# Edge passes of a three-layer GCN kernel: ScalarE issues the stores of its gelu rows, and the sync queue issues loads only

## The chip, the cores and the metric

The kernel runs on one core of a Trainium2 chip, as one launch. The metric is the device time of one execution in microseconds. All engines of the core take part: TensorE (PE), VectorE (DVE), ScalarE (ACT), GpSimd (POOL) and SyncE (SP), which computes nothing and issues DMAs. The kernel is written with explicit semaphores: each engine has its own list of instructions, which it goes through in order, and waits where the list says so.

## The reference

```
x: (50000, 256) f32;  src, dst: (25000,) int32, dst sorted
def _gcn_layer(x, src, dst, norm, W, b, n):        # src, dst with one self edge per node appended
    h = x @ W
    msg = h[src] * norm[:, None]
    return segment_sum(msg, dst, n) + b
g = _layernorm(x)
g = gelu(_gcn_layer(g, ..., W1, b1)); g = gelu(_gcn_layer(g, ..., W2, b2))
x = x + _gcn_layer(g, ..., W3, b3)
h = _layernorm(x)
weights = h @ wr + br                               # router: one weight per row
sel = top_k(weights, 25000)[:24999]
y = (gelu(h[sel] @ w1 + b1) @ w2 + b2) * weights[sel]
x = x + h + scatter(y at sel)
```

Most nodes have no incoming edge but their own, so their three layers need no gather. The others are recomputed in the edge passes.

## The kernel before, in words

The program is a row of phases with a barrier between them: the check that the edges are sorted, the node phase (up to about 1370 us of the profiled execution), the edge phase (about 1377 to 2540 us), the search for the selected rows beside the scatter of the edge results, and the FFN on the selected rows. The change touches the edge phase alone.

The edge phase works on ET = 196 tiles of 128 edges, with 256 floats per edge, in three passes, one for each layer ("first pass" is layer 0). A pass needs the whole result of the one before: its gathers start when all stores of the pass before have landed. A tile t of the first two passes goes like this:

- SP loads dst_row[t] (64 KB, the tile's 128 destinations copied to every partition, first pass only, load_row, L971) and own[t] (128 KB, the rows of the destinations themselves, load_own, L977). Both rings have seven buffers: load_row waits until VectorE has used tile t-7 (same_done), load_own until VectorE has summed tile t-7 (tot_done).
- POOL gathers the source rows msg[t] with an indirect DMA (L1015, ring of four: it waits for sum_done of tile t-4). In the first pass POOL also computes, once in four tiles, the scales of the destinations' layernorm (L1020, L1025).
- VectorE makes the matrix same[t] from dst_row[t] (make_same, L1163, first pass only), adds what the tile before carries over (carry, L1175), adds own after TensorE's sum (add_own, L1190) and splits off the low part (low_tile, L1198).
- TensorE sums with same[t] (L1063), turns the result (L1073) and multiplies it with the weights (L1087 for the bias, L394 to L396).
- ScalarE normalises own[t] (normalise_own, L1135, first pass only), rounds the turned tile to the high part (high_tile, L1105) and writes gelu of the product to eo[t % 4] (gelu_tile, L1113, eo_done). gelu_tile waits for E_ST of its slot, that is for the landing of the store of tile t-4, and for the product (pz_done).
- SP stores eo[t % 4] to the rows of the next layer (store_tile, L983) and waits for eo_done of the tile first.

The order on each engine is software-pipelined: `plain` and `turning` (a loop unrolled 28 times) go through "visits" i = 0, 1, 2, ..., and in each visit every stage of the list handles tile i minus its lag.

```
SP, before:   (load_row, 0), (load_own, 0), (store_tile, 6)
ScalarE:      (normalise_own, 0), (high_tile, 1), (gelu_tile, 2)
VectorE:      (make_same, 0), (carry, 1), (add_own, 2), (low_tile, 3)
TensorE:      (sum_tile, 0), (turn_tile, 1), (multiply_tile, 2)
```

So in SP's list the store of tile i-6 stands between the loads of tile i and those of tile i+1. The third pass has no gelu and no store of eo; there SP loads x into the same buffers.

Of the kernel before, what the change touches and what calls it, by code (L numbers as in the profile page):

```python
# [13 lines left out]
RING = 4  # L14
# [19 lines left out]
def plain(first, last, count, stages, unroll):  # L34

    for i in range(first, last):
        for body, lag, *more in stages:
            if 0 <= i - lag < count + sum(more):
                body(At(0, i - lag, unroll))  # L40

def turning(eng, first, last, stages, unroll):

    with eng.Fori(first // unroll, last // unroll) as group:
        for off in range(unroll):
            for body, lag, *_ in stages:
                body(At(group, off - lag, unroll))
# [20 lines left out]
def gnn_ffn(nc, x, src, dst, W1, b1, W2, b2, W3, b3, wr, br, w1, fb1, w2, fb2, out):  # L69
# [4 lines left out]
    ET = -(-E // P)  # L74
# [9 lines left out]
    U = 28  # L84
# [6 lines left out]
    with ExitStack() as ctx:  # L91
# [12 lines left out]
        def sems(name, n=RING):  # L104
            return [sem(f"{name}{i}") for i in range(n)]
# [84 lines left out]
        with phase() as block:  # L190
            @block.sync
            def _(sp):
                def line(a, n):
                    return a.rearrange("(o n) -> o n", o=1)[:, 0:n]

                sp.dma_start(e_dst[0:EP, :], dst.rearrange("(p c) -> p c", c=EC)).then_inc(u_ld, 16)
                sp.wait_ge(u_set, 1)

                sp.dma_start(e_next[0:EP - 1, :], dst[1:E - EC + 1].rearrange("(p c) -> p c", c=EC)).then_inc(u_ld, 16)
                sp.dma_start(e_next[EP - 1:EP, 0:EC - 1], line(dst[E - EC + 1:E], EC - 1)).then_inc(u_ld, 16)  # L200
                sp.dma_start(e_src[0:EP, :], src.rearrange("(p c) -> p c", c=EC)).then_inc(u_ld, 16)
                sp.dma_start(edge_dst.rearrange("(p c) -> p c", c=EC), dst.rearrange("(p c) -> p c", c=EC)).then_inc(u_copy, 16)
                sp.dma_start(edge_src.rearrange("(p c) -> p c", c=EC), src.rearrange("(p c) -> p c", c=EC)).then_inc(u_copy, 16)
                sp.wait_ge(u_copy, 32)
                sp.wait_ge(u_ready, 1)
                unsorted = sp.value_load(unsorted_i[0:1, 0:1], min_val=0, max_val=1)
                with sp.If(unsorted > 0):
                    with sp.Fori(0, E // CHUNK) as b:

                        sp.wait_ge(o_used, b + 1)  # L210
                        sp.dma_start(other_i[:, :], dst.rearrange("(b f) -> b f", f=CHUNK)[b].rearrange("(o f) -> o f", o=1)
                                     .to_broadcast([P, CHUNK])).then_inc(o_ld, 16)
# [91 lines left out]
        def ring(name, shape, dt=F32):  # L304
            return rings.enter_context(nc.sbuf_tensor(name, shape, dt))
# [612 lines left out]
        eo = ring("eo", [P, RING, D])  # L918
# [16 lines left out]
        M_LD, XE_LD, E_ST, OUT_ST = (sems(k) for k in ("m_ld", "xe_ld", "e_st", "oute_st"))  # L935
# [3 lines left out]
        ext3 = [None] + [r[EXT:ROWS, :].rearrange("(t p) d -> t p d", p=P) for r in rows[1:]]  # L939
# [5 lines left out]
        def total(layer, v):  # L945

            return v.n + layer * ET
# [5 lines left out]
        def visits(eng, stages, last):  # L953

            for layer in range(2):
                plain(0, U, ET, stages(layer), U)
                turning(eng, U, ET, stages(layer), U)
                plain(ET, ET + last, ET, stages(layer), U)
# [7 lines left out]
        with phase() as block:  # L966
            @block.sync
            def _(sp):
                def load_row(v):
                    at_least(sp, same_done, v.n - 6)  # L970
                    sp.dma_start(dst_row[:, v.at(7), :],  # L971
                                 turned_dst[v.n].rearrange("(o e) -> o e", o=1).to_broadcast([P, P])).then_inc(DR_LD[v.at(7)], 16)

                def load_own(layer):
                    def stage(v):
                        at_least(sp, tot_done, total(layer, v) - 6)
                        sp.dma_start(own[:, v.at(7), :], (ext3[layer] if layer else x_dst3)[v.n]).then_inc(O_LD[v.at(7)], 16)  # L977
                    return stage

                def store_tile(layer):  # L980
                    def stage(v):
                        sp.wait_ge(eo_done, total(layer, v) + 1)
                        sp.dma_start(ext3[layer + 1][v.n], eo[:, v.at(RING), :]).then_inc(E_ST[v.at(RING)], 16)  # L983
                    return stage

                def load_x(v):
                    alone(sp, x2e_done, v.n - RING + 1)
                    sp.dma_start(xe[:, v.at(RING), :], x_dst3[v.n]).then_inc(XE_LD[v.at(RING)], 16)

                def store_edge(v):  # L990
                    sp.wait_ge(fin3_done, v.n + 1)
                    sp.dma_start(edge_out3[v.n], x2[:, v.at(U), :]).then_inc(OUT_ST[v.at(RING)], 16)

                for layer in range(2):
                    for s in range(RING):
                        at_least(sp, E_ST[s], 16 * layer * ROUNDS)
                    stages = [*([] if layer else [(load_row, 0)]), (load_own(layer), 0), (store_tile(layer), 6)]
                    plain(0, U, ET, stages, U)
                    turning(sp, U, ET, stages, U)
                    plain(ET, ET + 6, ET, stages, U)  # L1000
                for s in range(RING):
                    sp.wait_ge(E_ST[s], 32 * ROUNDS)
                last_visit(sp, [(load_own(2), 0), (load_x, 3), (store_edge, 22)], 22)
                for s in range(RING):
                    sp.wait_ge(OUT_ST[s], 16 * ROUNDS)
# [90 lines left out]
            @block.scalar  # L1096
            def _(act):
                nc.scalar.preload_act_table(ACT.Gelu_apprx_tanh)

                def high_tile(layer):  # L1100
                    def stage(v):
                        n = total(layer, v)
                        act.wait_ge(et_done, n + 1)
                        at_least(act, pz_done, n - 1)
                        nc.scalar.activation(et_hi[:, v.at(2), :, :].rearrange("p k c -> p (k c)"), pE[v.at(2)][:, 0:D],  # L1105
                                             ACT.Copy).then_inc(eh_done, 1)
                    return stage

                def gelu_tile(layer):
                    def stage(v):  # L1110
                        at_least(act, E_ST[v.at(RING)], 16 * rounds(layer, v))
                        act.wait_ge(pz_done, total(layer, v) + 1)
                        nc.scalar.activation(eo[:, v.at(RING), :], pZ[v.at(2)][:, 0:D], ACT.Gelu_apprx_tanh).then_inc(eo_done, 1)  # L1113
                    return stage

                def spread_tile(v):

                    alone(act, sq3_done, v.n - 1)
                    alone(act, mean3_done, v.turn(4) + 1)
                    nc.scalar.activation(junk_a[:, v.at(2), :], x2[:, v.at(U), :], ACT.Square,  # L1120
                                         bias=minus_mean[:, bass.ds(v.n, 1)],
                                         accum_out=square_e[:, bass.ds(v.n, 1)]).then_inc(sq3_done, 1)

                def finish_tile(v):

                    act.wait_ge(dot3_done, v.n + 1)
                    alone(act, sc3_done, v.turn(4) + 1)
                    nc.scalar.activation(x2[:, v.at(U), :], x2[:, v.at(U), :], ACT.Identity, bias=shift_e[:, bass.ds(v.n, 1)],
                                         scale=one_e[:, bass.ds(v.n, 1)]).then_inc(fin3_done, 1)

                def normalise_own(v):

                    alone(act, O_LD[v.at(7)], 16 * (v.turn(7) + 1))
                    alone(act, scd_done, v.turn(4) + 1)
                    nc.scalar.activation(own[:, v.at(7), :], own[:, v.at(7), :], ACT.Identity,  # L1135
                                         bias=shift_d[:, bass.ds(v.n, 1)], scale=rs_d[:, bass.ds(v.n, 1)]).then_inc(on_done, 1)

                visits(act, lambda layer: [*([] if layer else [(normalise_own, 0)]), (high_tile(layer), 1), (gelu_tile(layer), 2)], 2)
                last_visit(act, [(high_tile(2), 1), (spread_tile, 8), (finish_tile, 19)], 19)

            @block.vector
# [714 lines left out]
```

## Time and profile before

| what | value |
|---|---|
| time, median of 3 runs | 4070.44 us (4068.85 to 4072.03) |
| time of the profiled execution | 4084.46 us |
| its span on the core | 4082.6 us |
| PE busy | 3489.8 us (85%) |
| VectorE busy | 2850.9 us (70%) |
| ScalarE busy | 2249.7 us (55%) |
| POOL busy | 2591.5 us (63%) |
| DMA | 683.94 MB, mean 168 GB/s |
| granted TensorE clock, mean | 0.941 of full speed |

Busy times are sums over the whole span, and matmuls overlap, so a share of 85% doesn't say that TensorE is the bound in a given pass. The waits before an instruction name what ended them. The DMA share is the mean busy share of the core's 16 DMA engines. DMAs started by SP travel in the hardware queue q1, those of POOL in q0; ScalarE's have a queue of their own, q10, which carries 0.05 MB in this kernel. An issue row of SP (SPq) is the time that the issuing takes, not the transfer.

### The profile page before, as it was taken

What the parts mean: (1) busy time and instruction counts of PE and PEld (TensorE: products, weight loads), DVE (VectorE), ACT (ScalarE), POOL (GpSimd) and SP (SyncE); (2) the same over time, 40 slices, a digit from 0 to 9 for tenths busy, and PEclk for the clock granted to TensorE, in tenths of its full rate; (3) what the DMA queues carried; (4) which work ended last, traced back from release to release, by engine and by line L of the source; (5) the groups of instructions that cost most, each with busy time, mean ns of one, the idle gap of its engine ahead of it and who ended that gap; (6) DMA issues with size and microseconds to landing.
All of it is one profiled execution on the core that took longest, in us unless ns stands there. A gap on an engine that the chain in (4) does not pass through costs nothing. (4 is left out here: it accounts for less than half of the span.)

```text
span 4082.6 us, 90481 instructions
## 1 busy us (share of the span) xinstructions
PE 3489.8 (85%) x24452; PEld 3196.2 (78%) x24452; DVE 2850.9 (70%) x8852; ACT 2249.7 (55%) x4527; POOL 2591.5 (63%) x2712
## 2 busy tenths in 40 slices
PE   4999999999999677779989887001999999999998
PEld 3998999999999566668877775001999999999997
DVE  3888999999888676667769998673445445445444
ACT  2677677677777455554446666000555555555554
POOL 4886677777878665555556665776555555555555
PEclk8999999999999899999999999555999999999999
DMA  5987888888665477768878887553111111111110
GB/s 96 178 231 230 275 278 287 273 285 273 213 207 200 150 215 215 210 201 248 243 231 241 262 256 240 170 180 115 44 45 42 50 43 43 50 42 45 47 31 16
DMA packets 525256, 683.94 MB, mean 168 GB/s; under 512 B 100772, under 2 KB 355899, under 8 KB 524767
## 3 DMA queue, kind: packets, MB, share of 16 engines
q1 hardware_dynamic: 427058, 506.24, 40.7%
q0 software_dynamic: 93456, 173.60, 15.1%
q8 instruction: 154, 2.52, 0.3%
q14 instruction: 188, 1.53, 0.1%
q10 hardware_dynamic: 4400, 0.05, 0.1%
HBM read 328.59 MB, written 363.29 MB: 169 GB/s over the span
## 5 line engine op out<-in xcount | busy, mean ns | idle before, releaser
L1799 DVE TENSOR_TENSOR hid_lo<-hid,hid_hi 128x512 fp32r<-128x512 f32 x416 | 287.6, 691 | 586.1 <-ACT hid_hi L1760 586.1
L396 PE MATMUL bank<-w_hi,xt_lo 128*128 128x256 f32 x2352 | 663.8, 282 | 0.0
L395 PE MATMUL bank<-w_lo,xt_hi 128*128 128x256 f32 x2352 | 662.6, 282 | 0.0
L394 PE MATMUL bank<-w_hi,xt_hi 128*128 128x256 f32 x2352 | 662.5, 282 | 0.0
L1756 ACT ACTIVATE hid<-bank,fb_col 128x512 f32<-128x512 f32 x416 | 287.0, 690 | 553.2 <-PE bank L1697 553.2
L1015 POOL DMA_INDIRECT msg<-rows,got_src x392 | 394.5, 1006 | 285.3 <-PE bank L1063 243.6
L1063 PE MATMUL bank<-msg,same 128*128 128x256 f32 x1176 | 382.8, 408 | 157.0 <-DVE msg L1175 118.7
L1711 PE MATMUL bank<-f_hi,hid_hi 128*128 128x256 f32 x1664 | 473.2, 284 | 0.0
L1714 PE MATMUL bank<-f_lo,hid_hi 128*128 128x256 f32 x1664 | 470.9, 283 | 0.0
L1713 PE MATMUL bank<-f_hi,hid_lo 128*128 128x256 f32 x1664 | 470.6, 283 | 0.0
L395 PEld LDWEIGHTS bank<-w_lo,xt_hi 128*128 128x128 f32 x2352 | 446.5, 190 | 26.4
L637 ACT ACTIVATE xt_hi<-bank 128x512 fp32r<-128x512 f32 x588 | 310.1, 599 | 278.0 <-PE bank L589 278.0
L1653 POOL DMA_INDIRECT out_dram<-y,put_i x208 | 207.3, 997 | 385.7 <-DVE y L1811 339.9
L394 PEld LDWEIGHTS bank<-w_hi,xt_hi 128*128 128x128 f32 x2352 | 447.8, 190 | 0.0
L396 PEld LDWEIGHTS bank<-w_hi,xt_lo 128*128 128x128 f32 x2352 | 446.6, 190 | 0.0
L746 DVE TENSOR_TENSOR xt_lo<-bank,xt_hi 128x512 fp32r<-128x512 f32 x588 | 368.9, 681 | 48.0 <-ACT xt_hi L637 44.7
L1105 ACT ACTIVATE et_hi<-bank 128x256 fp32r<-128x256 f32 x588 | 224.7, 382 | 306.2 <-PE bank L1073 304.6
L1175 DVE SCALAR_TENSOR_TENSOR msg<-bank,carry_by,msg 128x256 f32<-128x256 f32 x585 | 280.4, 479 | 128.1 <-PE bank L1063 62.8
L394 PE MATMUL bank<-w_hi,et_hi 128*128 128x256 f32 x1176 | 333.0, 283 | 0.0
L396 PE MATMUL bank<-w_hi,et_lo 128*128 128x256 f32 x1176 | 332.8, 283 | 0.0
L395 PE MATMUL bank<-w_lo,et_hi 128*128 128x256 f32 x1176 | 332.7, 283 | 0.0
L1695 PE MATMUL bank<-fx_hi,f_hi 128*128 128x512 f32 x832 | 330.4, 397 | 2.6 <-DVE wq L1794 2.6
(290 smaller groups left out, 10634.2 us busy)
## 6 DMA issues: line engine op xcount, KB each, us to landing
rows<-hid SPq DMA_DIRECT2D x392, 256.0 KB
rows<-n SPq DMA_DIRECT2D x196, 256.0 KB
rows<-eo SPq DMA_DIRECT2D x392, 128.0 KB
own<-rows SPq DMA_DIRECT2D x392, 128.0 KB
xin<-in_x_dram SPq DMA_DIRECT2D x195, 256.0 KB, 3.2
out_dram<-xin SPq DMA_DIRECT2D x195, 256.0 KB, 4.2
x_dst<-xd SPq DMA_DIRECT2D x98, 256.0 KB
own<-x_dst SPq DMA_DIRECT2D x196, 128.0 KB
```

What stands on the lines that cost most here:

```text
L394: nc.tensor.matmul(out_ps, hi(k), whi(k), start=False, stop=False, skip_group_check=True)
L395: nc.tensor.matmul(out_ps, hi(k), wlo(k), start=False, stop=False, skip_group_check=True)
L396: last = nc.tensor.matmul(out_ps, lo(k), whi(k), start=False, stop=(k == KC - 1), skip_group_check=True)
L637: nc.scalar.activation(xt_hi[:, l, v.at(2), :, :].rearrange("p k c -> p (k c)"), pT[l][:, :], ACT.Copy).then_inc(xh_done[l], 1)
L746: v_.tensor_tensor(xt_lo[:, l, v.at(2), :, :].rearrange("p k c -> p (k c)"), pT[l][:, :], xt_hi[:, l, v.at(2), :, :].rearrange("p k c -> p ...
L1015: g.indirect_dma_start(out=msg[:, t % RING, :], out_offset=None, in_=rows[layer], in_offset=bass.IndirectOffsetOnAxis(ap=ids, axis=0)).the ...
L1063: t_.matmul(pS[v.at(2)][:, 0:D], same[:, v.n, :], msg[:, v.at(RING), :], start=True, stop=True).then_inc(sum_done, 1)
L1695: t_.matmul(pA[f % 2][:, :], f1_hi[:, i, u], fx_hi[:, k, i, :], start=(i == 0), stop=False)
L1711: t_.matmul(y_ps, hid_hi[:, s, rr], f2_hi[:, f, :], start=(f == 0 and r % 2 == 0), stop=False, skip_group_check=True)
L1713: t_.matmul(y_ps, hid_lo[:, s, rr], f2_hi[:, f, :], start=False, stop=False, skip_group_check=True)
L1714: last = t_.matmul(y_ps, hid_hi[:, s, rr], f2_lo[:, f, :], start=False, stop=last_f, skip_group_check=True)
L1799: v_.tensor_tensor(hid_lo[:, f % 4, :], hid[:, f % 2, :], hid_hi[:, f % 4, :].bitcast(F32), ALU.subtract).then_inc(hl_done, 1)
```

## The change

store_tile moves from SP's block to ScalarE's. SP's list has no stage with a lag of 6 any more, and so no tail of six visits. ScalarE's list gets the store with a lag of 3 and placed ahead of gelu_tile: in visit i it issues the store of tile i-3, whose gelu was the last thing of the visit before, and then does gelu of tile i-2. The wait for eo_done stays, on ScalarE now, and so does the wait of SP for all stores between the passes. The third pass and all transfers' sizes are the same.

```
@@ SP
-                def store_tile(layer):
-                    def stage(v):
-                        sp.wait_ge(eo_done, total(layer, v) + 1)
-                        sp.dma_start(ext3[layer + 1][v.n], eo[:, v.at(RING), :]).then_inc(E_ST[v.at(RING)], 16)
-                    return stage
...
-                    stages = [*([] if layer else [(load_row, 0)]), (load_own(layer), 0), (store_tile(layer), 6)]
+                    stages = [*([] if layer else [(load_row, 0)]), (load_own(layer), 0)]
                     plain(0, U, ET, stages, U)
                     turning(sp, U, ET, stages, U)
-                    plain(ET, ET + 6, ET, stages, U)
@@ ScalarE
+                def store_tile(layer):
+                    def stage(v):
+                        act.wait_ge(eo_done, total(layer, v) + 1)
+                        nc.scalar.dma_start(ext3[layer + 1][v.n], eo[:, v.at(RING), :]).then_inc(E_ST[v.at(RING)], 16)
+                    return stage
...
-                visits(act, lambda layer: [*([] if layer else [(normalise_own, 0)]), (high_tile(layer), 1), (gelu_tile(layer), 2)], 2)
+                visits(act, lambda layer: [*([] if layer else [(normalise_own, 0)]), (high_tile(layer), 1), (store_tile(layer), 3), (gelu_tile(layer), 2)], 3)
```

```order
L971 ISA [waits u_set]
L971 DMA dst_row<-turned_dst 128x128
L977 ISA [waits u_ready]
L977 DMA own<-x_dst 128x256
L982 REGISTER_ALU
L983 ISA [waits u_rank]
L983 DMA rows<-eo 128x256
L971 ISA [waits u_set]
L971 DMA dst_row<-turned_dst 128x128
```

and after the change:

```order
L971 ISA [waits u_set]
L971 DMA dst_row<-turned_dst 128x128
L977 ISA [waits u_ready]
L977 DMA own<-x_dst 128x256
L54 REGISTER_ALU
L971 ISA [waits u_set]
L971 DMA dst_row<-turned_dst 128x128
```

The store with its wait for gelu is gone from between two tiles' loads.

ScalarE, in the loop of the first pass, before:

```order
L1135 ISA [waits o_done0,s_ids]
L1135 ACTIVATE own<-own,shift_d,rs_d 128x256
L1105 ACTIVATE et_hi<-bank 128x256 [waits o_used,o_ld]
L1113 ACTIVATE eo<-bank 128x256 [waits o_used,dot_done]
L1135 ISA [waits o_done1,s_ids]
L1135 ACTIVATE own<-own,shift_d,rs_d 128x256
```

and after the change (L1134, L1098, L1112 and L1106 are normalise_own, high_tile, store_tile and gelu_tile there):

```order
L1134 ISA [waits o_done1,s_ids]
L1134 ACTIVATE own<-own,shift_d,rs_d 128x256
L1098 ACTIVATE et_hi<-bank 128x256 [waits o_used,o_ld]
L1112 ISA [waits u_rank]
L1112 DMA rows<-eo 128x256
L1106 ACTIVATE eo<-bank 128x256 [waits o_used,dot_done]
L1134 ISA [waits o_done2,s_ids]
L1134 ACTIVATE own<-own,shift_d,rs_d 128x256
```

The store of the tile before stands between the rounding of one tile and the gelu of the next.

## Rows read from the trace of the kernel before

**Rows 1.** Busy time by stretch: the three edge passes, then 100 us of the third.

```profile
core 0: us, PE busy (x) PEld busy (x) DVE busy (x) ACT busy (x) POOL busy (x), PEclk, DMA share, GB/s
1377.20:1807.40 430.20, 332.86 (x2156) 288.18 (x2156) 291.93 (x786) 245.73 (x589) 252.00 (x294) 0.96 0.73 210
1807.40:2134.80 327.40, 300.08 (x2156) 273.20 (x2156) 236.82 (x587) 150.70 (x392) 186.51 (x197) 0.98 0.79 237
2134.80:2540.00 405.20, 354.63 (x2156) 289.15 (x2156) 382.71 (x1565) 264.91 (x775) 259.32 (x244) 0.96 0.84 251
...
2250.00:2350.00 100.00, 89.58 (x548) 72.95 (x548) 97.03 (x400) 68.56 (x199) 67.28 (x64) 0.98 0.89 263
```

**Rows 2.** Inner stretches: make_same in the first pass, gelu_tile in the second (count in brackets).

```profile
1400.00:1800.00 400.00, 66.00 (x186) 0.97 0.74 214
...
1830.00:2120.00 290.00, 69.27 (x180) 1.00 0.82 246
```

**Rows 3.** Waits in the first pass: waiting line, releaser, us in total, times, longest.

```profile
DVE same L1163 <- DMA dst_row<-turned_dst: 113.8, 105, 3.5
...
PE bank L1063 <- DVE msg L1175: 89.8, 88, 3.3
ACT eo L1113 <- PE bank L396: 89.5, 191, 1.2
```

**Rows 4.** Waits of the SP queue in the first pass.

```profile
SPq L983 <- ACT eo L1113: 100.5, 94, 7.3
SPq L977 <- DVE tot L1190: 1.6, 7, 0.5
```

**Rows 5.** Timeline in the first pass: start, us, engine, line, operation, idle before.

```profile
1603.34 0.39 ACT L1113 ACTIVATE eo<-bank 128x256 f32<-128x256 f32 x1 [1.17 <-PE bank L396]
...
1604.00 0.36 SPq L983 DMA_DIRECT2D rows<-eo  x1
...
1604.56 0.33 SPq L971 DMA_DIRECT2D dst_row<-turned_dst  x1
...
1605.08 0.33 SPq L977 DMA_DIRECT2D own<-x_dst  x1
...
1605.59 0.36 SPq L983 DMA_DIRECT2D rows<-eo  x1
...
1606.81 0.60 ACT L1135 ACTIVATE own<-own,shift_d,rs_d 128x256 f32<-128x256 f32 x1
...
1608.25 0.99 SPq L977 DMA_DIRECT2D own<-x_dst  x1
1608.31 0.34 DVE L1163 TENSOR_SCALAR same<-dst_row,turned,norm 128x128 f32 x1 [1.53 <-DMA dst_row<-turned_dst]
...
1611.01 0.38 ACT L1113 ACTIVATE eo<-bank 128x256 f32<-128x256 f32 x1 [0.51 <-PE bank L396]
```

**Rows 6.** Waits in the second pass.

```profile
ACT eo L1113 <- PE bank L396: 99.7, 196, 0.8
...
DVE msg L1175 <- DMA msg<-rows,got_src: 50.7, 30, 10.4
```

**Rows 7.** Timeline of ScalarE and SP in the second pass.

```profile
2001.72 0.39 ACT L1113 ACTIVATE eo<-bank 128x256 f32<-128x256 f32 x1 [0.49 <-PE bank L396]
...
2002.13 0.35 SPq L983 DMA_DIRECT2D rows<-eo  x1
...
2002.31 0.39 ACT L1105 ACTIVATE et_hi<-bank 128x256 fp32r<-128x256 f32 x1 [0.20 <-PE bank L1073]
...
2003.20 0.39 ACT L1113 ACTIVATE eo<-bank 128x256 f32<-128x256 f32 x1 [0.51 <-PE bank L396]
```

**Rows 8.** DMA issues by tile: ScalarE's two of a later phase, SP's dst_row (ns, min/median/max).

```profile
L1370 ACTq DMA_DIRECT2D spill_dram<-spill x2: 367/418/470, 2780.9 to 2781.3; - x2
...
L971 SPq DMA_DIRECT2D dst_row<-turned_dst x196: 331/333/2502, 1376.4 to 1794.3; - x196
```

**Rows 9.** DMA issues of the node phase: KB each, median us from issue to landing.

```profile
out_dram<-xin SPq DMA_DIRECT2D x195, 256.0 KB, 4.2
```

**Rows 10.** DMA queues from 1400 to 1800 us: packets, MB, share of 16 engines' time.

```profile
q1 hardware_dynamic: 80244, 60.96, 51.0%
q0 software_dynamic: 8883, 24.26, 22.8%
```

## The prediction

> **What bounds the kernel now.** I read the busy time by stretch first, to see what each edge pass costs [rows 1]: the first takes 430.2 us, the second 327.4 and the third 405.2, one behind the other, so what a pass loses or gains goes into the total in full. In none of the first two is an engine full: in the first TensorE is busy 333 of 430 us, VectorE 292, POOL 252, ScalarE 246, and the DMA engines 0.73 of it. So something waits. Away from the ends a tile takes 400 us / 186 = 2.15 us in the first pass and 290 / 180 = 1.61 us in the second [rows 2].
>
> The waits say for what [rows 3]. In the first pass VectorE stands 105 times, 113.8 us in all, before make_same until dst_row has landed. TensorE's 89.8 us behind the carry are the same stall one engine on, since carry stands behind make_same in VectorE's list. The rival reading, that the buffers of dst_row come free too late, is excluded by SP's own waits [rows 4]: for VectorE it waits 1.6 us in the pass, for gelu before its store 100.5 us, in 94 of 196 tiles. The load is late because it stands behind a store that waits for gelu.
>
> One turn of that loop can be followed in the timeline [rows 5]. Gelu of a tile t starts at 1603.34; its store is issued at 1604.00, and dst_row of tile t+7 at 1604.56. It lands just before 1608.31, 3.75 us later, after VectorE has stood 1.53 us. Behind that make_same come carry t+6, add t+5 and low part t+4, so gelu t+4 starts at 1611.01. That is four tiles in 7.67 us, of which 3.92 are work and issue and 3.75 the landing. At the mean of 2.15 us the landing would be 4 x 2.15 - 3.92 = 4.7 us (my estimate, if the loop bound every tile). Seven buffers of dst_row thus give a head start of only about four tiles. Where landings are quick, SP itself is the next limit: its three issues start 0.52 to 0.56 us apart, 1.59 us a tile (1604.00 to 1605.59) [rows 5].
>
> In the second pass the loop is harmless, since own is used two visits later and no VectorE wait for it shows. VectorE waits there 50.7 us for gathers [rows 6], which POOL issues after sum_done of four tiles before; the change doesn't touch that.
>
> **The change, part by part.**
>
> *SP loses the store and its wait.* It now waits only for tot_done of seven tiles before, and dst_row of the next tile follows 0.52 us later. Counted in VectorE's visits, add of tile t is in visit t+2 and dst_row of t+8 is needed in visit t+8: six tiles, against four from gelu. At 1.83 us a tile that is 11.0 us, less about 0.9 us (make_same and carry stand ahead of add in its visit), the 0.47 of the add and the two issues, 0.85: some 8.7 us for a landing of 4 to 5. The wait of 113.8 us should be nearly gone. Taken alone, 113.8 us / 196 = 0.58 us a tile would leave 1.57 us.
>
> *What is late next.* The DMA engines. A tile's transfers take 0.74 x 2.15 = 1.59 us of all 16 of them [rows 2], and they are the same after the change. At a share of 1.00 that is 1.59 us a tile. The shares reached elsewhere in this phase are 0.82 in the second pass [rows 2], 0.84 in the third and 0.89 in its best 100 us [rows 1], which give 1.94, 1.89 and 1.79 us. I take 0.87, near the best, because seven tiles of loads can now queue up: 1.59 / 0.87 = 1.83 us. The first pass gains 196 x (2.15 - 1.83) = 63 us. Bounds: 1.59 us a tile is 110 us, 1.94 is 41 us.
>
> *ScalarE gains 392 issues.* The trace has only two DMA issues of ScalarE, 0.37 and 0.47 us [rows 8]; SP's cost 0.36 and the next starts 0.56 later [rows 5]. So 0.4 to 0.56 us a tile. The cover is the slot between high part and gelu: in the second pass ScalarE rounds from 2002.31 for 0.39 us and then stands 0.51 us until the product is there [rows 7]; such idle time before gelu is 89.5 us in the first pass and 99.7 in the second [rows 3, 6], about 0.5 us a tile. If the queue issues while the rounding is still running, nothing shows. If it must wait for the rounding's end, gelu is late by at most 0.56 - 0.51 = 0.05 us, and ScalarE in the first pass needs 0.60 + 0.39 + 0.56 + 0.38 = 1.93 us a tile, which would be the bound and leave 196 x 0.22 = 43 us. No row shows a DMA issue beside an activation of the same engine; I take the hidden one, because the issue is work of the queue and not of the arithmetic, as SP, which has none, issues too; 1.93 us stays as an end.
>
> *The eo buffers.* Before, a store is issued 0.41 us after the start of its gelu, and gelu four tiles on starts 4 x 1.48 = 5.92 us after it, so it may take 5.5 us [rows 7]. Now the store stands behind the next rounding: between 2002.35 and 2002.7 by that row, for the gelu at 2001.72 + 5.92 = 2007.64, so 4.9 to 5.3 us. The nearest landings are the 3.75 above and 4.2 us for a store of 256 KB [rows 9]; no gelu waits for a DMA now. I take zero. If stores took 6 us, three tiles plus 0.5 us would have to hold one: 1.83 us a tile, 43 us more in the second pass and nothing in the first. At the ends of the passes the last store is issued straight after the last gelu, as now: zero. The third pass is unchanged: zero.
>
> *Second pass.* Own is loaded in time before and after; the gathers wait as before. Zero, between 10 us less (stores and own no longer behind each other in q1) and 43 us more.
>
> **Sum.** The profiled execution took 4084.46 us; 4084.46 - 63 = 4021. The median of the runs is 14.0 us below it, and 4070.4 - 63 gives **4007 us**.
>
> **The rivals.** *(a) ScalarE's issue isn't hidden, but short*: 1.93 us a tile in the first pass, nothing in the second: 4070 - 43 = 4027, and with stalls on top 4035 to 4062. For it: ScalarE's list of the first pass is the longest after VectorE's; against: the idle 0.5 us before gelu.
>
> *(b) Nothing is gained*: the landing of dst_row is long because the DMA engines are busy, not because it is issued late, and grows with the head start, as more loads stand in the queue. Then a tile stays at 2.15 us: 4062 to 4078. Against it: a share of 0.74 leaves a quarter of the DMA time unused, and SP waits 100.5 us with free buffers. The Trainium skill speaks for this one (DMA: Bandwidth & Descriptors, Issuing engines are not separate DMA queues): starting DMAs from several engines saves only the time to initiate them, all run on the same 16 DMA engines. By that rule alone the change would give only SP's issue time, which isn't what SP waits for, and the time would be that of this rival. The trace agrees as far as one can see, the shares of q1 and q0, 51.0% and 22.8%, adding up to the 0.74 [rows 10], but the rule says nothing on what a store's wait holds up.
>
> *(c) Slower: the issue on ScalarE is long and blocks it.* Some of SP's issues take far more than 0.33 us: 0.99 at 1608.25 [rows 5], up to 2.5 [rows 8]. If ScalarE's took 1.0 us on average, with no activation meanwhile, a tile would need 0.60 + 0.39 + 0.38 + 1.0 = 2.37 us in the first pass and 0.39 + 0.38 + 1.0 = 1.77 in the second: 43 + 31 us more, 4144. At 0.9 us it is 24 + 12 us, 4106. It decides from 0.78 us in the first pass (2.15 - 1.37) and 0.84 in the second (1.61 - 0.77). Against it: the median of 0.33 [rows 8]. A page of the Trainium skill gives it a reason (Perfetto Trace Analysis, DMA Instruction — HWDGE (DVE, Sync)): the descriptor generator is locked for one sequencer at a time, and the profiled span contains the wait for the lock. The long rows of SP agree in kind; no row here shows two sequencers at that lock.
>
> That the change doesn't do what it says is excluded by the two listings: SP has no store left in the two passes, ScalarE has one in each visit.
>
> **How the numbers follow.** My forecast, 3970 to 4035, gets 0.64. Rival (a) above it gets 0.12, rival (b) 0.10, rival (c) 0.14. A measurement of this kernel can tell about 0.2%, 8 us, from no change: faster is 0.64 + 0.12 = 0.76, same 0.10, slower 0.14. The range goes down to 3968 (the bound of 110 us would be 3960, at a DMA share that no stretch shows) and up to 4068, through rival (a) and the better half of (b); it leaves out the rest of (b), (c) and a little below. The likeliest case alone is 3970 to 4035.
>
> **What would show it.** Right: the wait of make_same for dst_row under 20 us, SP's waits for tot_done in place of those for gelu, a DMA share near 0.87 and a first pass of about 367 us, the second within 10 us of 327, the idle time of ScalarE before gelu still named after TensorE. Wrong: gelu waiting for the landing of rows (eo too few), issue rows of ScalarE of 0.8 us or more, or dst_row still waited for with its issue several tiles earlier. If VectorE then waits for the gathers of the first pass for tens of us, the term of the DMA share was sized by the wrong limit.

## The result and the profile after

| | median us | runs |
|---|---|---|
| before | 4069.64 | 4 (4060.94 to 4072.03) |
| after | 4034.22 | 4 (4033.29 to 4037.35) |
| ratio | 0.9918 | 95% interval 0.9901 to 0.9935 |

The change makes the kernel 35 us faster, 0.8%. The forecast was 63 us, with a range of 3968 to 4068. Its direction and its mechanism hold; its size is 0.56 of what was forecast. The same pair of kernels on another chip gave 0.992 (0.9905 to 0.9934).

The profiled execution took 4037.35 us against 4084.46 before, 47 us less. The one of before lay 14 us above its median, so the traces show a little more gain than the medians. By stretches, the three passes of the edge phase after the change, in the form of [rows 1], and then the inner stretches of the first two:

```profile
1373.50:1753.00 379.50, 324.74 (x2156) 282.93 (x2156) 293.84 (x787) 240.65 (x589) 252.09 (x294) 0.95 0.81 239
1753.00:2083.90 330.90, 306.42 (x2156) 275.89 (x2156) 237.03 (x587) 150.69 (x392) 186.69 (x197) 0.98 0.82 235
2083.90:2489.00 405.10, 356.01 (x2156) 289.85 (x2156) 380.81 (x1552) 260.12 (x761) 258.11 (x242) 0.97 0.84 250
1400.00:1740.00 340.00, 296.28 (x1982) 258.63 (x1980) 267.75 (x721) 220.81 (x541) 230.61 (x269) 0.97 0.83 245
```

The first pass lost 51 us, from 430.2 to 379.5; the second gained 3.5. The third looks the same in these stretches, which end in the work behind it; from its first load of own to its last store of edge_out it went from 411.6 to 416.4 us. In its inner 340 us ScalarE wrote 181 tiles (the row below), 1.88 us a tile against 2.15 [rows 2], and the DMA share rose from 0.74 to 0.83.

```profile
1400.00:1740.00 340.00, 69.56 (x181) 0.97 0.83 245
```

The waits of the first pass, which answer to [rows 3], then those of the SP queue, which answer to [rows 4]:

```profile
ACT eo L1106 <- PE bank L396: 75.8, 181, 1.2
DVE msg L1174 <- DMA msg<-rows,src_i: 45.2, 48, 2.7
...
PE bank L1056 <- DVE msg L1174: 33.0, 40, 2.2
...
ACT own L1134 <- issue: 26.3, 23, 3.8
...
DVE tot L1189 <- ACT own L1134: 21.1, 13, 3.9
```

```profile
SPq L977 <- DVE tot L1189: 152.2, 180, 4.4
```

The wait of make_same for dst_row, 113.8 us before, is now 1.8 us in 3 times:

```profile
who waited for it (us, times):
  DVE same L1162: 1.8, 3
```

Two waits stand in its place. The carry waits 45 us for the gathers (3 before), and VectorE stands 21 us because normalise_own came late on ScalarE. SP now waits for VectorE's buffers, 180 times, as it should: it is ahead.

ScalarE's timeline shows the hidden issue that the prediction could only bound (start, us, operation):

```profile
1601.83 0.60 ACT L1134 ACTIVATE own<-own,shift_d,rs_d 128x256 f32<-128x256 f32 x1
...
1602.28 0.35 ACTq L1112 DMA_DIRECT2D rows<-eo  x1
1602.34 0.36 ACT L1098 ACTIVATE et_hi<-bank 128x256 fp32r<-128x256 f32 x1
```

The issue runs from 1602.28 to 1602.63, while normalise_own runs until 1602.43 and the rounding from 1602.34. In this row ScalarE's queue issues a DMA beside its activations, even ahead of the one that precedes it in the list, and the arithmetic loses nothing. But other rows of the same engine show what moving the store did cost:

```profile
L45 ACTq COMPARE_BRANCH  x1: 45/45/45, 1480.5 to 1480.5; - x1
L45 ACTq FUSED_REGOPS  x1: 64/64/64, 1483.9 to 1483.9; - x1
```

```profile
1484.39 0.60 ACT L1134 ACTIVATE own<-own,shift_d,rs_d 128x256 f32<-128x256 f32 x1 [3.58 <-issue]
...
1537.31 0.60 ACT L1134 ACTIVATE own<-own,shift_d,rs_d 128x256 f32<-128x256 f32 x1 [3.79 <-issue]
...
1591.43 0.60 ACT L1134 ACTIVATE own<-own,shift_d,rs_d 128x256 f32<-128x256 f32 x1 [3.71 <-issue]
```

At the end of each round of its loop (28 tiles) ScalarE's queue branches back at 1480.5 and does the first instruction of the body only at 1483.9. This is so after all five backward branches of the first pass (1484, 1537, 1591, 1645 and 1699 us), each with a second idle spell of 0.7 to 1.3 us one tile later, and in none of the first pass of the kernel before, where the first instruction of the body follows the branch within 0.3 us. In the second pass, whose body is shorter, it is not seen either.

The kernel before had such stands elsewhere, and its trace could have warned. One branch of ScalarE in its node phase, where a round has about 630 instructions and the first of the body comes 4.3 us after the branch:

```profile
L45 ACTq COMPARE_BRANCH  x1: 45/45/45, 583.2 to 583.2; - x1
L45 ACTq FUSED_REGOPS  x1: 50/50/50, 587.5 to 587.5; - x1
```

and the first activation of the body after the branch at 2300.1 in its third pass, where a round has 329; there the first instruction comes 0.2 us after the branch and the second only 4.4 us later:

```profile
2304.78 0.38 ACT L1105 ACTIVATE et_hi<-bank 128x256 fp32r<-128x256 f32 x1 [3.92 <-PE bank L1073]
```

### The profile page after: what moved, and what is told of

It reads as the page before. It is cut to its first block and busy times, and to the rows that moved or that the text cites. A ratio compares the mean times of both kernels' runs of the same rounds, so it can differ in the third digit from the quotient of the medians.

```text
span 4035.5 us, 90609 instructions
## 1 busy us (share of the span) xinstructions
PE 3489.0 (86%) x24452; PEld 3195.1 (79%) x24452; DVE 2854.6 (71%) x8852; ACT 2244.2 (56%) x4527; POOL 2592.1 (64%) x2712
## 5 line engine op out<-in xcount | busy, mean ns | idle before, releaser
L1098 ACT ACTIVATE et_hi<-bank 128x256 fp32r<-128x256 f32 x588 | 223.4, 380 | 254.7 <-PE bank L1066 232.7
```

## The experiments

The experiments ran on four chips. All ratios are against the kernel before on the same chip (median 4056 to 4061 us there), so runs of different chips are best compared by their ratios.

| run | ratio | 95% interval | median us | first pass | second pass |
|---|---|---|---|---|---|
| the change | 0.992 | 0.9905 to 0.9934 | 4027.1 | 383 | 327 |
| store on SP, lag 9 | 0.9851 | 0.9837 to 0.9865 | 3999.3 | 361 | 327 |
| store on SP, lag 7 | 0.9877 | 0.9861 to 0.9894 | 4007.5 | 366 | 317 |
| store on SP, lag 5 | 1.0257 | 1.024 to 1.0274 | 4162.7 | 523 | 318 |
| change, ScalarE without loop | 0.9843 | 0.9828 to 0.9858 | 3996.9 | 361 | 325 |
| before, ScalarE without loop | 1.0005 | 0.9993 to 1.0017 | 4061.2 | 422 | 320 |
| lag 9, two more instructions | 0.9865 | 0.9848 to 0.9881 | 4002.3 | 358 | 326 |
| lag 9, four more instructions | 0.9925 | 0.9906 to 0.9945 | 4027.4 | 385 | 321 |
| before, 7 gather buffers | 0.9957 | 0.9944 to 0.9971 | 4041.3 | 419 | 304 |
| change, 7 gather buffers | 0.9805 | 0.9791 to 0.9819 | 3980.6 | 356 | 304 |
| lag 9, 7 gather buffers | 0.9787 | 0.9774 to 0.98 | 3970.0 | 347 | 305 |
| change, without loop, 7 gather buffers | 0.9707 | 0.9694 to 0.9721 | 3938.9 | 320 | 305 |

The passes are in us of the profiled execution: the first from its first load of own to that of the second, the second from there to the first load of x in the third, which comes 1.8 us after the third's first load of own. With four gather buffers the second pass lies between 317 and 331 us, whatever the edit, and the first pass of kernels that differ in nothing that bears on it between 419 and 431; only differences beyond that are used.

The change itself ran with them:

> The change itself, unaltered, on the chip of the runs beside it, so that they can be compared directly: its ratio to the kernel before should again be 0.990 to 0.9935.

It did, at 0.992.

### Is it the place of the store, or the engine that issues it?

```
-    stages = [..., (load_own(layer), 0), (store_tile(layer), 6)]
+    stages = [..., (load_own(layer), 0), (store_tile(layer), 9)]
...
-    plain(ET, ET + 6, ET, stages, U)
+    plain(ET, ET + 9, ET, stages, U)
```

> Stores stay on SP, in q1, but with a lag of 9 tiles instead of 6, so that gelu is long done when SP comes to the store. Theory 'place' (dst_row was late because it stood behind a store that waited): make_same waits under 20 us for dst_row, first pass 360 to 380 us, total 4010 to 4035 us, as good as the change or better, since ScalarE's loop stays short. Theory 'engine' (the gain comes from ScalarE's own queue or from SP's saved issue time): no gain, 4065 to 4075 us.

60 us faster than before, where the change gained 35 in the first measurement and 29 on the chip of these runs, with ScalarE and its queue untouched. That is 11 us beyond the better end of what I had expected. SP's waits in its first pass:

```profile
SPq L977 <- DVE tot L1190: 20.3, 33, 3.3
SPq L983 <- ACT eo L1113: 11.4, 12, 1.8
```

The waits for gelu fell from 100.5 to 11.4 us, and make_same's for dst_row to 1.9. Theory "place" holds, and "engine" falls as the cause of the change's gain.

### Is the loop of the prediction the right size?

Lags of 5 and 7 take away and add one tile of head start.

> The kernel before with the store on SP at a lag of 5 tiles instead of 6. By the loop of the prediction a head start of four tiles becomes one of three: 3 P = 3.92 + landing, with a landing of 3.75 to 4.7 us, gives 2.56 to 2.87 us a tile against 2.15: first pass 80 to 140 us longer, total 4135 to 4200 us. If the loop were not the bound, the total would stay within 10 us of before.

> The same with a lag of 7: five tiles of head start, 5 P = 3.92 + landing, so 1.53 to 1.72 us a tile from the loop, under the 1.8 us that the run with a lag of 9 reached. The loop should be hardly felt: first pass 360 to 375 us, total 3998 to 4015 us, within 12 us of the run with a lag of 9.

What was waited for before make_same, with lag 5 and then with lag 7:

```profile
  DMA dst_row<-turned_dst: 214.0, 149
```

```profile
  DMA dst_row<-turned_dst: 36.9, 61
```

With lag 5 the first pass took 523 us, some 90 to 100 us more than before, within the 80 to 140 expected, and the total lies within its bounds. With lag 7 the total is 8 us above that of lag 9, again as expected. The loop of 4 P = 3.92 + landing is the bound of the first pass of the kernel before, and one tile more nearly lifts it.

### What are ScalarE's stands of 3.4 us?

```
-    visits(act, lambda layer: [..., (store_tile(layer), 3), (gelu_tile(layer), 2)], 3)
+    for layer in range(2):
+        plain(0, ET + 3, ET, [..., (store_tile(layer), 3), (gelu_tile(layer), 2)], U)
```

> The change, with ScalarE's first two passes written out without a loop. In the trace of the change ScalarE stands 3.4 to 3.8 us after each of the five backward branches of the first pass. Theory 'branch': those stands go, VectorE's 21 us of waits for own with them, total 4012 to 4022 us. Theory 'load' (own landed late and the stand only looks like a branch's): they stay, total 4030 to 4038 us.

> The kernel before, with ScalarE's first two passes written out without a loop: the control of the run above. Theory 'branch', with the shorter loop body free of the stand: 4066 to 4074 us. If code without a loop is faster by itself: 4050 to 4060 us.

The change without the loop reaches 0.9843, 62 us under before and 30 under the change, where I had expected 12 to 22. In the profiles 22 us of the 30 lie in the first pass (383 to 361), where the five stands with the second idle spell of each round are 23 us. The other 8 lie in the third pass, whose code is the same in all these kernels: from the first load of own to the last store of edge_out it takes 416 us in the change, 408.5 with ScalarE's first two passes written out, and 412 in the kernel before. The control shows no gain from straight code as such: its 4061.2 us falls between the two ranges that I had stated, and the ratio of 1.0005 decides. So the stands belong to the loop. Whether its length or the DMAs in it make them, two kernels with lag 9 and padding tell apart; their stores are on SP, so ScalarE's loop has no DMA (range(4) in the second):

```
     def normalise_own(v):
+        for _ in range(2):
+            act.sem_inc(PASSED[0], 1)
```

> The run with the store on SP at a lag of 9, with two more instructions in each visit of ScalarE's first pass, which only count a semaphore up that nobody waits for there, and are done in some 0.02 us each: the loop body grows by 56 instructions, and nothing else changes. Theory 'branch' (the length of the loop body decides whether a backward branch costs 3.4 us): ScalarE stands after the branches again, total 15 to 30 us over the run with a lag of 9. If the stand comes from the DMA issues in the body, or from own's landing: no change, within 5 us.

> As the padded run before, with four instructions more in each visit instead of two. Counted from the traces, a round of ScalarE's loop in the first pass has about 240 instructions in the kernel before, 296 with the padding of two (no stand, 4002 us), 326 in the change (a stand of 3.4 us at each branch), and here 352. Theory 'length' (what matters is whether the body is longer than something between 296 and 326): stands of 3 to 4 us after the five branches, first pass 375 to 385 us, total 4015 to 4030 us. Theory 'DMA in the body' (the stand comes from the DMA issues that only the change has in this loop): no stand, total 3998 to 4006 us.

With two more instructions in each visit nothing happened (4002.3 against 3999.3 us). The expectation of 15 to 30 us more was wrong, because I had not counted how long the change's own body is. (From one branch of the first pass to the next the traces hold 245 instructions in the kernel before, 301 with the padding of two, 329 in the change and 357 with the padding of four; the counts in the expectation are some 5 lower, 3 for the change.) With four, ScalarE's timeline has the stands, after each of the five branches:

```profile
1478.19 0.60 ACT L1137 ACTIVATE own<-own,shift_d,rs_d 128x256 f32<-128x256 f32 x1 [4.25 <-issue]
...
1531.97 0.60 ACT L1137 ACTIVATE own<-own,shift_d,rs_d 128x256 f32<-128x256 f32 x1 [4.08 <-issue]
```

and the run lost 28 us to the one with lag 9 (in the profiles 24 in the first pass, where the stands are 21, and 4 in the third), though the 56 instructions beyond the first 56 take only 0.02 us each. The stand comes with the length of the body, and a DMA that the body issues isn't needed for it.

What the engine waits for is in the traces too: a queue q14 whose packets are of the kind "instruction". Its row for ScalarE's five rounds of the first pass, in the kernel before, in the change, with lag 9 and two more instructions, and with four more:

```profile
q14 instruction: 2, 0.02, 0.0%
...
q14 instruction: 27, 0.22, 0.3%
...
q14 instruction: 2, 0.02, 0.0%
...
q14 instruction: 27, 0.22, 0.2%
```

These are packets of 8 KB. The row doesn't say for which engine they are, but their times do: in the change three follow each of the five branches, 1.4 to 2.1, 4.3 to 5.0 and 6.7 to 7.7 us behind it; in the kernel before, and with a padding of two, none follows any. The two kernels with stands load instructions in every round, and the two without hardly load any. The change without the loop also loads (9 packets in 240 us), but shows no stand: what costs is the return to instructions that have to be loaded again. Length isn't all. In the third pass, where a round has 329 instructions in every kernel, the kernel before stands once behind each branch, 3.0 to 4.3 us ahead of the second instruction of the body; the change stands there for 2.4 to 4.0 us and also 1.9 to 2.5 us ahead of the first, and that is the pass that grew by 5 us. Where the body lies among ScalarE's instructions thus seems to matter as well; no run varied that alone.

### What was late next?

```
-    msg = ring("msg", [P, RING, D])
+    msg = ring("msg", [P, 7, D])
...
-    at_least(pool, sum_done, n - RING + 1)
+    at_least(pool, sum_done, n - 7 + 1)
```

with the same count in the semaphores M_LD and wherever msg is indexed. To make room, junk3, veps3 and one_e of the third pass lie on buffers of the first.

> The change, with seven buffers for the gathered rows instead of four (three small buffers share memory to make room). Theory 'gather latency' (VectorE's 45 and 50 us of waits for gathers are what is late next): both nearly gone, first pass 345 to 360 us, second 295 to 310, total 3980 to 4005 us. Theory 'DMA share' (the 16 engines are the limit at about 0.85): the waits only change their name, total 4025 to 4036 us.

> The kernel before with seven buffers for the gathered rows alone. In its first pass VectorE waits 3 us for gathers and 114 for dst_row, in the second 51 for gathers. Theory 'place': the first pass stays at 425 to 430 us, the second falls to 300 to 308 us as in the change with seven buffers; total 20 to 28 us under before. If the gathers were the hidden bound of the first pass too, that pass would fall below 410 us.

In the kernel before, the deeper ring does nothing measurable for the first pass, which was expected, as its bound is the loop, and cuts the second to 304 us. In the change it cuts both. "Gather latency" holds for both passes of the change. In the first it gains 27 us in the profiles (383 to 356), with the stands still there. The kernel before with seven buffers gained only 15 us by the medians, where I had expected 20 to 28, and its first pass of 419 us lies 6 under the stated range, within what such passes differ by.

> Stores on SP with a lag of 9, and seven buffers for the gathered rows. Theory 'gather latency': first pass 335 to 355 us, second 295 to 305 us, 35 to 50 us under the run with lag 9 alone. Theory 'DMA share' (no stretch goes beyond a share of 0.9): the first pass can't be under 1.59 / 0.9 x 196 + 10 = 356 us, so under 10 us are gained there and 22 in the second pass.

> The change with ScalarE's two passes written out, and seven buffers for the gathered rows. Theory 'branch': 15 to 30 us under the run with the seven buffers and the loop, which still has the five stands. Against the run with lag 9 and seven buffers: theory 'place' says the same within 8 us, theory 'engine' (a second hardware queue helps by itself) says at least 10 us less.

Here both theories of the first run are partly right. With lag 9 the first pass falls to 347 us, under the 356 that a share of 0.9 would allow, though the total gained only 29 us on lag 9 alone, not 35 to 50. With ScalarE as the issuer and no loop the first pass falls to 320, and the total is 31 us under that of lag 9 with seven buffers, and 42 under the change with its loop, where I had said 15 to 30: now the issuing engine does matter. The waits of ScalarE in the first pass with lag 9 and seven gather buffers:

```profile
ACT eo L1114 <- DMA rows<-eo: 51.2, 59, 2.2
...
DVE tot L1191 <- ACT own L1136: 26.7, 45, 1.9
```

and with the change without its loop instead of lag 9:

```profile
ACT eo L1107 <- DMA rows<-eo: 8.1, 8, 1.6
```

With lag 9, gelu waits until the store of four tiles before has landed. SP hardly waits in that run (13.5 us for gelu, 7.2 for VectorE in the pass), so its three issues of 0.52 to 0.56 us, 1.59 us a tile [rows 5], leave it little slack at 1.7 us a tile. In the inner first pass SP starts a store 1.8 us after the end of its gelu (the median), against 0.9 in the run with lag 9 and four gather buffers, and 0.2 where ScalarE issues without a loop. So the stores are issued late. That SP's issue time alone makes them late, and not the lag of 9 with only four eo buffers or the queue shared with the loads, was not tried separately. The last run is also the fastest: 117 us, 2.9%, under the kernel before. Its inner stretch shows how far the DMA engines go:

```profile
1400.00:1660.00 260.00, 257.06 (x1823) 231.85 (x1823) 248.59 (x663) 190.55 (x498) 216.43 (x252) 1.00 0.96 295
```

A DMA share of 0.96 and 295 GB/s, with TensorE busy 0.99 of the stretch and VectorE 0.96: which of the three is the limit there isn't shown.

## Why the prediction was right, and where its size was off

*What bounds the kernel.* Right. One row was misread, without harm to the sum: the 50.7 us of waits for gathers belong to the second and third passes together, and the second alone has 40.3. The wait for dst_row fell from 113.8 to 1.8 us, and the two lags beside 6 moved the time as the loop says.

*SP loses the store.* Right: only the waits for buffers are left on SP.

*What is late next: a DMA share of 0.87, 1.83 us a tile, 63 us.* This term was off. The change reached 1.88 us a tile at a share of 0.83, and by the medians 35 us. Two things are in it. The larger one is a term that the sum held at zero, the next one. The other is that the limit had the wrong name: VectorE waited for gathers, which have four buffers, and with seven the same transfers went at 0.96. My 0.87, read off other stretches, described what a kernel with four gather buffers reaches (0.88 in the change without the loop) and not a limit of the DMA engines. The prediction's last paragraph had named that outcome as its mis-sizing.

*ScalarE gains 392 issues, taken as hidden.* The issue is hidden where the timeline was read, but the term isn't zero. The prediction counted the issues and not the instructions: with address arithmetic, the move and the issue, the stores make the loop body a third longer, 245 to 329 instructions, and each of the five backward branches then costs 3.4 us or more. Without the loop the change measured 62 us, against a forecast of 63, so this term is nearly all of the difference: 30 us by the medians, in the profiles 22 in the first pass and 8 in the third. That the rest fits to a microsecond is partly luck, as its limit had the wrong name. The measured 4034 us also lies at the very edge of the likeliest case, 3970 to 4035, and as near to what rival (a) gave, 4027 to 4062, so the time alone would not have told the two apart; the hidden issue, at least, speaks against (a).

*The eo buffers.* Right in size: gelu waits 2.8 us in 4 times in the whole trace for a store's landing.

*Second pass: zero.* Right, within what single executions differ by anyway (3.5 us here).

*Third pass: zero.* Off by 5 us. None of its code was changed, but ScalarE stands twice behind each of its branches instead of once. That the 5 us come from this was not shown by a run of its own.

*Rival (c), long issues that block ScalarE*, didn't happen: the median issue is 0.338 us, the longest 1.3. It had the right engine, and the wrong mechanism. *Rival (b), only SP's issue time is saved*: the landing didn't grow with the head start enough to matter, as the wait for dst_row of 1.8 us shows. The rule of the Trainium skill behind it (DMA: Bandwidth & Descriptors, Issuing engines are not separate DMA queues) is not contradicted: the run with lag 9 shows that the same gain is to be had on one queue, so it was never a matter of queues. What the rule calls usually small, the issue time, is likely what decides between the two kernels with seven gather buffers, where a tile takes 1.6 to 1.7 us and three issues 1.59.

## What to carry to other kernels

A store in a queue of loads must not be issued before its data are surely there: count how many tiles of head start the loads keep behind its wait, and solve the closed loop (head start times period = work + landing) for the period. With four gather buffers, increasing the store's lag on the same queue cost nothing here and gave more than moving it to another engine. When a step is moved into another engine's unrolled loop, count that loop's instructions before and after, look at the first instructions after each backward branch, and at the rows of the instruction queue for the loop's rounds. A share of DMA time reached elsewhere is no limit until the buffers in front of it have been made deeper.

## What the runs showed of the hardware

- A backward branch of ScalarE's queue is all but free with 245 and 301 instructions in the first pass's loop body (the next instruction within 0.3 us), and leaves the engine idle for 3.4 to 4.5 us with 329 and 357. With the stands, 27 packets of 8 KB pass through the instruction queue q14 in five rounds; without them, 2.
- ScalarE's queue issued a DMA while two of its activations ran (1602.28 us); its issue takes 0.338 us at the median, about SP's 0.333 to 0.35.
- With gathers of 1 KB rows, 1 KB stores and loads, and 512 B broadcasts of one row, the 16 DMA engines ran at a share of 0.96 and 295 GB/s for 260 us.
